# Transposes of x1 and of one group's probabilities done by VectorE and moves instead of TensorE, on eight cores

**Profiler page.** The page is one execution under the profiler, slowest core; times in us unless marked ns, Lnnn a source line. Parts: engine busy times, 40 slices in busy tenths (PEclk is TensorE's granted clock), DMA queues, the critical chain, the costliest instruction groups (busy, mean ns, idle before and its releaser), DMA issues.

```text
span 191.5 us, 3818 instructions; the slowest of 8 cores (189.7 to 191.5 us)
## 1 busy us (share of the span) xinstructions
PE 183.1 (96%) x1418; PEld 177.4 (93%) x1418; DVE 139.8 (73%) x276; ACT 101.5 (53%) x282; POOL 70.6 (37%) x80
## 2 busy tenths in 40 slices
PE   7999999999989999999999999999999999999970
PEld 6899999999979999999999998999999999999960
DVE  1384769999969866699499669856796266699654
ACT  3273589688676974683079245971731213642420
POOL 2000200507400015952155388500595716868200
PEclk9999999999999999999999999999999999999998
DMA  5875977697970027431400620004303040021111
GB/s 97 246 221 121 219 227 125 192 229 163 217 280 15 0 58 201 110 126 22 108 0 26 204 73 0 3 0 136 80 0 103 3 141 23 2 86 41 41 43 41
DMA packets 12435, 19.27 MB, mean 101 GB/s; under 512 B 1536, under 2 KB 10240, under 8 KB 12416
## 3 DMA queue, kind: packets, MB, share of 16 engines
q1 hardware_dynamic: 12416, 19.02, 37.4%
HBM read 13.77 MB, written 1.57 MB: 80 GB/s over the span
## 4 chain that ended last, share of the span: by engine, by line
PE 82%; DMA 7%; DVE 4%; SPq 2%; issue 2%; ACT 1%; DVEq 0%; ACTq 0%
PE psum L506 69%; DMA stage<-w_in 4%; PE psum L603 4%; PE psum L555 3%; PE psum L629 3%; DMA stage<-watt_in 3%; PE psum L652 2%; PE psum L613 1%; DVE w_lo L875 1%; SPq L423 1%; SPq L434 1%; DVE probs L937 1%; DVE probs L913 0%; DVE ctxT L951 0%; DVE neg_max L921 0%
## 5 line engine op out<-in xcount | busy, mean ns | idle before, releaser
L506 PE MATMUL psum<-x1T_hi,w_hi 128*128 128x256 f32 x162 | 45.3, 280 | 0.0
L506 PE MATMUL psum<-x1T_hi,w_lo 128*128 128x256 f32 x162 | 45.2, 279 | 0.0
L506 PE MATMUL psum<-x1T_lo,w_hi 128*128 128x256 f32 x162 | 45.2, 279 | 0.0
L1111 POOL TENSOR_TENSOR hT_lo<-hT,hT_hi 128x256 fp32r<-128x256 f32 x36 | 28.2, 796 | 41.4 <-DVE hT_hi L984 41.4
L782 ACT ACTIVATE hT<-psum,cols 128x256 f32<-128x256 f32 x48 | 21.8, 476 | 24.1 <-PE psum L506 17.7
L506 PE MATMUL psum<-w_hi,hT_hi 128*128 128x384 f32 x96 | 33.0, 344 | 0.0
L506 PE MATMUL psum<-w_lo,hT_hi 128*128 128x384 f32 x96 | 32.5, 339 | 0.0
L506 PE MATMUL psum<-w_hi,hT_lo 128*128 128x384 f32 x96 | 32.5, 338 | 0.0
L506 PEld LDWEIGHTS psum<-x1T_hi,w_hi 128*128 128x128 f32 x162 | 30.4, 188 | 0.1
L506 PEld LDWEIGHTS psum<-x1T_hi,w_lo 128*128 128x128 f32 x162 | 30.4, 188 | 0.0
L506 PEld LDWEIGHTS psum<-x1T_lo,w_hi 128*128 128x128 f32 x162 | 30.4, 188 | 0.0
(11 more groups left out here) (112 smaller groups left out, 381.4 us busy)
## 6 DMA issues: line engine op xcount, KB each, us to landing
stage<-w_in SPq DMA_DIRECT2D x6, 768.0 KB, 7.5
probsT<-probs SPq DMA_DIRECT2D x16, 128.0 KB, 2.7
stage<-watt_in SPq DMA_DIRECT2D x8, 192.0 KB, 5.9
x<-x_in SPq DMA_DIRECT2D x4, 384.0 KB, 4.6
x_gamma<-x_in SPq DMA_DIRECT2D x4, 384.0 KB, 4.3
out<-y SPq DMA_DIRECT2D x8, 192.0 KB, 1.9
xT<-xT_in SPq DMA_DIRECT2D x3, 384.0 KB, 4.6
stage<-watt_in SPq DMA_DIRECT2D x2, 384.0 KB, 6.5
```

What stands on the lines that cost most here:

```text
L506: done = nc.tensor.matmul(out, left[a](step), right[b](step), start=first and n == 0 and m == 0, stop=last and n == len(steps) - 1 and m == 2,
L1111: nc.gpsimd.tensor_tensor(hT_lo[:, f, :], hT[:, f % RING, :], plain(hT_hi[:, f, :]), ALU.subtract).then_inc(hT_lo_by_pool.sem, 1)
```

**Timings so far.**

| | before |
|---|---|
| time, median of 3 runs | 194.53 us (193.93 to 194.7) |
| the profiled execution: its own time | 193.32 us |
| the profiled execution: its span, slowest core | 191.5 us (cores 189.7 to 191.5 us) |
| TensorE busy | 183.1 us, 1418 matmuls |
| VectorE busy | 139.8 us, 276 instructions |
| ScalarE busy | 101.5 us, 282 instructions |
| GpSimd busy | 70.6 us, 80 instructions |
| granted TensorE clock by core | 0.989 to 0.997 |

**Task.**

```python
scores = jnp.einsum('bhqd,bhkd->bhqk', q, k) * scaling   # q, k, v = split_heads(x @ w + b)
scores = scores + attn_bias[:, None, :, :]
attn = jax.nn.softmax(scores, axis=-1)
ctx = jnp.einsum('bhij,bhjd->bhid', attn, v)
ctx = ctx.transpose(0, 2, 1, 3).reshape(b, n, d)
attn_out = ctx @ wo + bo
x = _rmsnorm(x + attn_out, alpha1, gamma1)               # this is x1
ff = jax.nn.silu(x @ w1 + b1) @ w2 + b2                  # 384 -> 1536 -> 384
x = _rmsnorm(x + ff, alpha2, gamma2)
...
x = _layernorm(x + _L0_gnn_ref(x, ...), axis=-1)        # the layer's input plus its output
```

**Patch.** x1 of groups 1 to 3 is now turned by VectorE in 32 by 32 blocks (`turn_x1`) and carried across partitions by four moves per tile (`cross_x1`), through parts of `qkT` and `xT`; ScalarE and VectorE then split it from SBUF, not from PSUM. The probabilities of group 1 go the way that those of groups 2 and 3 went before. Group 0 stays as it was. The orders of all engines are new; those of SyncE and TensorE are shown.

```diff
@@ -32,56 +32,57 @@
 SYNC_ORDER = """
-    xT.1:0 ident.0:0 rows.0:0 adj.0:0 heads.0:0-1 wo.0:1 xT.2:0 wo.0:2 w1.0:2 wo.0:0 x1.0:0 heads.1:0-1 rows.0:1
-    adj.1:0 w2.0:1 ctx.0:0-1 rows.0:2 w2.0:0 xT.3:0 ctx.0:2-3 heads.2:0-1 w2.0:2 adj.2:0 w1.0:0 ctx.1:0 w1.0:1
-    ctx.1:1-3 rows.0:3 heads.3:0 cross.2:0 x1.1:0 x_gamma2.0:0 heads.3:1 adj.3:0 cross.2:1 ctx.2:0-3 x1.2:0
-    x_gamma2.1:0 cross.3:0 out.0:0-1 ctx.3:0-1 cross.3:1 ctx.3:2-3 x1.3:0 out.1:0-1 x_gamma2.2:0 x_gamma2.3:0 out.2:0-1
-    out.3:0-1
+    adj.0:0 xT.1:0 rows.0:0 heads.0:0 wo.0:0 heads.0:1 wo.0:1 xT.2:0 wo.0:2 ident.0:0 x1.0:0 w1.0:2 heads.1:0 rows.0:1
+    heads.1:1 adj.1:0 w1.0:0 ctx.0:0-1 w2.0:1 cross.1:0 rows.0:2 ctx.0:2-3 heads.2:0 xT.3:0 heads.2:1 w2.0:0 w2.0:2
+    adj.2:0 cross.1:1 w1.0:1 ctx.1:0-1 rows.0:3 ctx.1:2 x1.1:0 cross.2:0 heads.3:0 x_gamma2.0:0 heads.3:1 ctx.1:3
+    adj.3:0 x1_cross.1:0 cross.2:1 x1_cross.1:1 ctx.2:0-1 x1.2:0 ctx.2:2-3 cross.3:0 x1_cross.2:0-1 ctx.3:0-1
+    x_gamma2.1:0 out.0:0-1 cross.3:1 x1.3:0 ctx.3:2-3 out.1:0 x1_cross.3:0-1 out.1:1 x_gamma2.2:0 x_gamma2.3:0
+    out.2:0-1 out.3:0-1
 """
...
 TENSOR_ORDER = """
-    v.0:0-1@6,7 qk.1:0-1@0,1 scores.0:0-1@2,3,4,5 qk.1:2-5@6,0,1,2 qk.2:0@3 probsT.0:0@6,0 v.1:0@1 qk.2:1-3@2,3,6
-    context.0:0@4 probsT.0:1@5,7 scores.1:0-1@0,2,3,4 context.0:1@7 v.1:1@5 attention_out.0:0@0 qk.2:4-5@2,1
-    probsT.1:0@6,7 v.2:0-1@2,1 context.1:0@5 attention_out.0:1@6 qk.3:0-4@7,3,4,0,5 probsT.1:1@6,7 scores.2:0-1@3,4,0,5
-    x1T.0:0@6 context.1:1@7 x1T.0:1@3 qk.3:5@4 v.3:0-1@6,4 attention_out.1:0@3 up.0:0-11@2,1,7,2,1,7,2,1,7,2,1,7
-    attention_out.1:1@2 context.2:0@1 down.0:0@7 down.0:1-5 down.0:6@0 down.0:7-11 scores.3:0-1@5,1,3,2 x1T.1:0-1@7,0
-    context.2:1@5 attention_out.2:0@1 up.1:0-5@7,0,6,5,7,0 attention_out.2:1@6 up.1:6-11@5,7,0,4,5,1 down.1:0@6
-    down.1:1 x1T.2:0@7 context.3:0@0 x1T.2:1@4 down.1:2-3 up.2:0-3@5,3,1,7 down.1:4-5 up.2:4@4 down.1:6@2 down.1:7-11
-    up.2:5-9@0,5,3,1,6 attention_out.3:0@2 context.3:1@7 down.2:0@4 down.2:1 up.2:10-11@0,5 down.2:2-3
-    attention_out.3:1@3 down.2:4-5 down.2:6@1 down.2:7-9 x1T.3:0-1@6,7 down.2:10-11 up.3:0-11@0,5,2,3,6,7,4,0,5,2,3,6
-    down.3:0@7 down.3:1-5 down.3:6@1 down.3:7-11
+    v.0:0-1@6,7 qk.1:0@0 scores.0:0-1@1,2,3,4 qk.1:1-4@5,0,1,2 probsT.0:0@6,7 qk.1:5@5 qk.2:0-1@0,1 context.0:0@6
+    scores.1:0@2,3 probsT.0:1@5,4 scores.1:1@7,0 qk.2:2-5@1,6,2,3 context.0:1@4 attention_out.0:0@5 v.1:0-1@1,6
+    v.2:0-1@2,4 attention_out.0:1@3 context.1:0@1 qk.3:0@5 v.3:0@6 qk.3:1-2@7,0 x1T.0:0-1@3,5 qk.3:3-5@1,7,0
+    scores.2:0-1@1,3,5,7 context.1:1@0 v.3:1@1 attention_out.1:0@3 up.0:0-11@2,4,0,2,4,0,2,4,0,2,4,0 down.0:0@5
+    context.2:0@3 attention_out.1:1@2 down.0:1-5 down.0:6@7 down.0:7-8 scores.3:0-1@4,0,2,3 context.2:1@5 down.0:9-11
+    up.1:0-2@4,0,6 attention_out.2:0@1 up.1:3-9@7,4,0,6,7,5,4 attention_out.2:1@0 down.1:0@6 down.1:1 up.1:10-11@7,1
+    context.3:0@5 down.1:2-5 down.1:6@4 down.1:7-11 up.2:0-6@2,3,7,1,0,5,6 attention_out.3:0@4 context.3:1@2 up.2:7@3
+    down.2:0@7 up.2:8-10@1,0,5 attention_out.3:1@6 up.2:11@2 down.2:1-5 down.2:6@3 down.2:7-11
+    up.3:0-10@4,1,0,5,2,6,7,4,1,0,3 down.3:0@5 up.3:11@2 down.3:1-5 down.3:6@6 down.3:7-11
 """
...
...
@@ -115,7 +116,7 @@
     PAIRS = KD
     BANKS = 8
     QUARTERS = 4
-    TURNED = range(2, G)
+    TURNED = range(1, G)
     SPARE = DH // PAIRS
     assert DH + SPARE == 64 and HEADS == 2 * PAIRS + 2
 
@@ -223,6 +224,8 @@
         ctx_done = signal("ctx_done", TILES)
         wo_done = signal("wo_done", TILES)
         x1T_done = signal("x1T_done", TILES)
+        x1_turned = signal("x1_turned", TILES)
+        x1_crossed = [signal(f"x1_crossed{t}", 16 * QUARTERS) for t in range(TILES)]
         up_done = signal("up_done", KF)
         down_done = signal("down_done", TILES)
 
@@ -302,6 +305,28 @@
                 return by_heads(quarters[:, :, heads, :])
             return in_quarters(probs[:, heads, :])
 
+        def x1_quarters(t):
+
+            return qkT[:, 0, 0:KD, :].rearrange("p k n -> p (k n)")[:, t * D : (t + 1) * D]
+
+        def crossed_x1(t):
+
+            return xT[:, :, :].rearrange("p k n -> p (k n)")[:, t * D : (t + 1) * D]
+
+        def by_chunks(ap):
+
+            return ap.rearrange("p (i k r) -> p k i r", i=QUARTERS, k=KD)
+
+        def x1T_source(g, t):
+
+            if g > 0:
+                return by_chunks(crossed_x1(t))
+            return bank("x1T", g, t)[:, 0:D].rearrange("p (k i r) -> p k i r", k=KD, i=QUARTERS)
+
+        def x1T_tile(out, t):
+
+            return out[:, :, tokens(t)].rearrange("p k (i r) -> p k i r", i=QUARTERS)
+
         def by_heads(ap):
 
             return ap.rearrange("p j h r -> p h j r")
@@ -403,7 +428,10 @@
 
                 if g > 0:
 
-                    sp.wait_ge(x1T_done.sem, x1T_done.at(g - 1, TILES))
+                    if g == 1:
+                        sp.wait_ge(x1T_done.sem, TILES)
+                    else:
+                        sp.wait_ge(x1_turned.sem, x1_turned.at(g - 2, TILES))
                     sp.wait_ge(x1_b2_done.sem, x1_b2_done.at(g - 1, TILES))
                 sp.dma_start(x1[:, :, 0:D], group(x_d, g, k=TILES)).then_inc(x1_in.sem, 16)
 
@@ -445,6 +473,18 @@
                 size = P // QUARTERS
                 for i in range(QUARTERS):
                     sp.dma_start(probsT[:, i, :, :], probs[i * size : (i + 1) * size, :, :]).then_inc(crossed.sem, 16)
+
+            def cross_x1(g, t):
+
+                sp.wait_ge(x1_turned.sem, x1_turned.at(g - 1, t + 1))
+                if g == 1:
+                    sp.wait_ge(xT_split.sem, xT_split.at(G - 2, 1))
+                else:
+                    sp.wait_ge(x1T_split.sem, x1T_split.at(g - 1, t + 1))
+                size = P // QUARTERS
+                quarters = crossed_x1(t).rearrange("p (i n) -> p i n", i=QUARTERS)
+                for i in range(QUARTERS):
+                    sp.dma_start(quarters[:, i, :], x1_quarters(t)[i * size : (i + 1) * size, :]).then_inc(x1_crossed[t].sem, 16)
 
             def load_ident(_, n):
                 sp.dma_start(ident[:, :], ident_d).then_inc(ident_in.sem, 16)
@@ -762,14 +802,14 @@
                 ).then_inc(squares1_done.sem, 1)
 
             def x1T_high(g, t):
-                act.wait_ge(x1T_done.sem, x1T_done.at(g, t + 1))
                 if g > 0:
+                    act.wait_ge(x1_crossed[t].sem, x1_crossed[t].at(g - 1, 16 * QUARTERS))
                     act.wait_ge(up_done.sem, up_done.at(g - 1, KF))
                 else:
-
+                    act.wait_ge(x1T_done.sem, t + 1)
                     act.wait_ge(qk_done.sem, qk_done.at(1, QK))
                     act.wait_ge(v_done.sem, v_done.at(1, TILES))
-                nc.scalar.copy(x1T_hi[:, :, tokens(t)], bank("x1T", g, t)[:, 0:D].rearrange("p (c n) -> p c n", c=KD)).then_inc(x1T_hi_done.sem, 1)
+                nc.scalar.copy(x1T_tile(x1T_hi, t), x1T_source(g, t)).then_inc(x1T_hi_done.sem, 1)
 
             def silu(g, f):
 
@@ -970,11 +1010,22 @@
                 dve.wait_ge(x1_scaled.sem, x1_scaled.at(g, t + 1))
                 nc.vector.tensor_tensor(x1[:, t, 0:D], x1[:, t, 0:D], row("gamma1"), ALU.add).then_inc(x1_done.sem, 1)
 
+            def turn_x1(g, t):
+
+                dve.wait_ge(x1_done.sem, x1_done.at(g, t + 1))
+                if g == 1:
+                    dve.wait_ge(scores_done.sem, scores_done.at(2, TILES))
+                else:
+                    dve.wait_ge(x1_crossed[t].sem, x1_crossed[t].at(g - 2, 16 * QUARTERS))
+                nc.vector.transpose(
+                    x1_quarters(t).rearrange("p (j k r) -> p j k r", j=QUARTERS, k=KD),
+                    x1[:, t, 0:D].rearrange("p (k r j) -> p j k r", k=KD, j=QUARTERS),
+                ).then_inc(x1_turned.sem, 1)
+
             def x1T_low(g, t):
                 dve.wait_ge(x1T_hi_done.sem, x1T_hi_done.at(g, t + 1))
                 nc.vector.tensor_tensor(
-                    x1T_lo[:, :, tokens(t)], bank("x1T", g, t)[:, 0:D].rearrange("p (c n) -> p c n", c=KD),
-                    plain(x1T_hi[:, :, tokens(t)]), ALU.subtract,
+                    x1T_tile(x1T_lo, t), x1T_source(g, t), plain(x1T_tile(x1T_hi, t)), ALU.subtract,
                 ).then_inc(x1T_split.sem, 1)
 
             def hidden_high(g, f):
@@ -1173,7 +1224,7 @@
     def by_chunk(a):
         return a.reshape(-1, P).T
 
-    turned = np.arange(G) % (G // CORES) >= 2
+    turned = np.arange(G) % (G // CORES) >= 1
     key_order = [32 * j + r for r in range(32) for j in range(4)]
     x_by_key = x.reshape(G, TILES, N, D).copy()
     x_by_key[turned] = x_by_key[turned][:, :, key_order]
```

More of the change, by code:

```diff
@@ L52 @@
+    context.3:0@5 down.1:2-5 down.1:6@4 down.1:7-11 up.2:0-6@2,3,7,1,0,5,6 attention_out.3:0@4 context.3:1@2 up.2:7@3
+    down.2:0@7 up.2:8-10@1,0,5 attention_out.3:1@6 up.2:11@2 down.2:1-5 down.2:6@3 down.2:7-11
+    up.3:0-10@4,1,0,5,2,6,7,4,1,0,3 down.3:0@5 up.3:11@2 down.3:1-5 down.3:6@6 down.3:7-11
 """
 SCALAR_ORDER = """
```

(35 more changed lines are left out.)

**Forecast.** TensorE was taken to bound the kernel nearly everywhere; 2.28 us of x1 and 2.04 us of probability transposes saved (4.3 us) took 194.5 to 190.2 us, and 0.6 us lost in the start gave 190.8 us, range 189.2 to 193.6 us.

**Outcome.** Change in run time: +2.9%.

The changed kernel is slower: its fast-to-fast ratio to the kernel before is 1.0288 (95% interval 1.0253 to 1.0324), which is 200.2 us against 194.6 us. The median of its six executions is 200.56 us, and that of the kernel before, run beside them, is 194.62 us. All ratios here leave out executions in which one die ran at a lower clock; plain medians may contain such executions, so the ratios are what to compare.

A forecast was written before the change was run, and what follows sets the result against it.

The forecast's parts named there:

- The time of the x1 transposes taken off TensorE: Middle of the kernel: three groups' x1 transposes leave TensorE, saving 0.81, 0.33 and 0.48, and 0.66 us, together 2.28 us.
- The longer chain of x1 would be hidden behind other TensorE work: Between successive groups' up-projections: a chain of about 8 us hides behind ten or more microseconds of other TensorE work.
- A gain of 2.04 us for the second group's probabilities: Two sets of eight probability transposes leave TensorE, at 1.02 us a set, shortening the run by 2.04 us.
- The cost of the start: From 32 to 68 us, VectorE's added turns may hold TensorE back by up to 1.4 us; 0.6 us taken as lost.
- The way to a slower kernel that the forecast named: From 32 to 68 us: probability moves queue behind weight loads, first up-projection about 6 us later, 196.5 us; slower 0.11.

**Why the prediction was wrong.**

**Main cause.** The change was forecast to bring 190.8 us and took about 200.2 us (ratio 1.0288). The main cause is in the list of issues of SyncE, the engine that starts the transfers. A load that depends on nothing late, that of the last group's x (its input, from which q, k and v are computed), stands behind the moves of the second group's probabilities, which wait for that group's softmax, and behind context moves of the first group. With this load alone put ahead of both, the kernel took 195.1 us, ratio 1.0066, so this one step holds some three quarters of the loss. In the changed kernel's trace the load went out at 47 to 51 us, in the one before at 37 us; TensorE waited 0.9 to 2.5 us for its split and VectorE 1.8 to 3.8 us for its landing. The first up-projection began at 71.4 us in the mean of the cores for 65.5 us before, and at 68.5 us with the load moved: that is half of the mean delay of the start. The other half isn't due to this load, and with the load moved the kernel was still slower than before.

A semaphore that one issue waits for holds back every issue behind it: SyncE issued nothing from 39.3 to 45.2 us on the slowest core, and then eight more issues came ahead of the load, which needed nothing but a split done long before. Not all of the load's delay comes from the probabilities: the context moves behind them became free only at 47.9 us, and in a kernel of the same orders without the moves of these probabilities the load still went out at 45.6 to 47.0 us. There TensorE waited for its split on no core. The Trainium skill, "DMA: Bandwidth & Descriptors", section "Anatomy of one DMA — SWDGE (gpsimd) path", says that DMA engines do not wait on semaphores and that such a wait happens on the issuing sequencer before dispatch. These transfers are SyncE's and not GpSimd's, and the gap in SyncE's timeline agrees with the sentence.

**The time of the x1 transposes taken off TensorE, put at 2.28 us: right in kind.** From the first up-projection to the end the cores took 123.5 us for 125.2 us before, 1.7 us less. With the start of the kernel before and x1 turned as in the change, the kernel took 192.7 us against 193.9 us, ratio 0.9919: the turned x1, with the orders that go with it, pays by itself.

**The longer chain of x1 would be hidden behind other TensorE work: right.** The turn of a tile of x1 on VectorE took 0.87 us, not the 0.69 us taken for it, and its moves landed in 2.0 us, not 2.7 us. No core's TensorE waited for the split of a moved x1 in the changed kernel.

**A gain of 2.04 us for the second group's probabilities: wrong.** Their transposes were taken off TensorE, but TensorE did not end its start earlier for it. It had next to no idle time from 20 to 68 us before (0.8 us at most on any core), so it seemed safe to count what it no longer does as won. What failed is that the replacement is a path of latency: normalise, turn twice (0.69 us each), four issues (2.5 to 3.5 us together), landing (2.7 us), and the next tile's scores may not be written over the probabilities before that. Put into the orders that the kernel before has for the start, with the load ahead of the moves, this path made TensorE wait 3.6 to 4.8 us for the moves, and the kernel came to ratio 1.0304 (with TensorE's transposes in the same place it was 0.9919).

**The cost of the start, put at 0.6 us: this is the step that failed.** The forecast let VectorE's added work hold TensorE back by 0.6 us in the start: 1.4 us more of it where the engine was busy for 33.1 of 36 us. The first up-projection came 5.9 us later in the mean of the cores instead. VectorE was in fact less busy from 44 to 56 us on the slowest core (8.3 us for 10.4 us), because it waited; on five other cores it then had no idle time from 56 to 68 us, as its work had come late. What the start costs is set by what waits for what in the in-order lists, and SyncE's list was not in the sum at all, though the diff showed the load move from ahead of the context moves to behind the probabilities' moves.

**The way to a slower kernel that the forecast named: near, but turned round.** It had the moves of the probabilities queue behind weight loads, for 196.5 us, with a chance of 0.11 for slower. The queue was the right place, but here the moves held back a load.

**The spread of the cores was missed.** On one core a late landing went through to the end: the load of the scores' bias was first used 7.2 us after its issue, with VectorE waiting 3.6 us for it, where three others used theirs after 4.0 us without a wait for it; that core's probabilities were moved 3.7 to 4.1 us later than theirs and its first up-projection came 6 us later. The slowest core sets the time, and the spans spread over 6.4 us for 1.8 us before. The slowest core itself was late for another reason, which comes next.

**A second price on the slowest core is the clock.** After a wait of 1.7 us near 20 us its granted clock from 20 to 32 us was 0.72 in the mean, and 0.86 from 56 to 68 us around the wait of 2.5 us; the two levels of TensorE's clock are 1.2 and 2.4 GHz, so part of these stretches ran at the lower one. Before, all cores stood at 1.00 there. The Trainium skill, "TensorE: Matmul & The Clock Gate", section "Part 1: The HAM clock gate (the "warmup" mystery)", says that the throttled state is the default and that activity releases it. On this core both dips come with its longest waits, which agrees; a core that waited 2.2 us in the second stretch kept 1.00, so a wait doesn't always bring a dip. By 34 us this core was 3 to 4 us behind the others: its bias load went out at 34.2 us, theirs at 30.2 to 31.2 us. Up to 32 us its TensorE had stood idle for 3.1 us and theirs for 3.6 to 4.7 us, so it is the lower clock that put this core behind them. The other seven cores of the changed kernel kept 1.00 in both stretches and were late all the same, and one of them had a span of 198.9 us, so the clock adds to the cause and isn't it.

**What stays open.** With the load moved, the first up-projection still begins 3.0 us later than before, though TensorE has 2 us less to do; ahead of it TensorE stands idle for 5.0 us in the mean of the cores, where it was 6.9 us in the changed kernel and 1.7 us in the one before. Putting the two moves of the last heads side by side as well gave 67.3 us and ratio 1.0028 (0.9995 to 1.0060), not clear of 1.0066 (1.0036 to 1.0097). With the load alone moved, VectorE was busy for 11.0 to 12.0 us of the 12 us from 56 to 68 us, by core, so VectorE's added work may hold a part of the rest; no run tested it. The waits left are several of 0.3 to 1.6 us (context moves, the context of the first group, the first up-projection's inputs); they weren't taken apart. SyncE's list of the kernel before, put under the new orders in the start, has the load early and still gave ratio 1.0218. Going back to TensorE for the second group's probabilities under the new orders gave ratio 1.0253, but with 2.1 us of waits from the places where the transposes were put back, so that run doesn't part the order from the moves. Why the bias load of single cores lands late is open too.

**What to carry to other kernels.**

When work goes from a busy engine to moves, read the issuing engine's list as one more in-order engine: for each load behind a move, ask what the move waits for, and put loads whose conditions are long met ahead of it. Price such an exchange by latency, not by busy time, in stages where everything depends on the step before, and expect it to pay where other work fills the path: here the turned x1 paid in the later groups (ratio 0.9919), and the turned probabilities of the second group didn't in the start (ratio 1.0304 with everything else the same). If eight cores run and the slowest counts, look at the spread of the cores too.

**What the runs showed of the hardware.**

- A VectorE transpose of 128x384 took 868 ns and one of 128x512 took 687 ns: the smaller one reads with a step of four elements and writes into another tile, the larger one works in place on plain rows. Which of these costs the time was not tried.
- Four moves between partitions kept SyncE for 2.5 to 3.5 us in the start, 0.54 us an issue at best and up to 1.5 us on the slowest core, which is more than the TensorE transposes (1.0 us) that they replace.
- On four of the eight cores VectorE waited for one and the same 128 KB load in the start, and used it 4.5, 4.6, 5.8 and 7.2 us after its issue; the others used it after 4.0 us without waiting for it. The program is the same on each.
